# Local attention scores with a contraction of 128 partitions instead of 32

## The diff under test

The tiles q, k and qs get 128 partitions. Each of the four groups of eight channels starts on a multiple of 32 partitions, and the 24 partitions behind it are zero. GpSimd clears q and VectorE clears k in the first block. The number of columns, the number of instructions in the loop and the bytes of the spreads are as before. The staging copies and the clearing of `qs` span 128 partitions.

```diff
-        q = sb("q0", [4 * CQ, B, WP, WP], F32R)
-        k = sb("k0", [4 * CQ, B, WP, WP], F32R)
+        q = sb("q0", [P, B, WP, WP], F32R)
+        k = sb("k0", [P, B, WP, WP], F32R)
...
                 pool.memset(inside[:], 0.0).then_inc(ins_set, 1)
+                pool.memset(q[:].bitcast(F32), 0.0)
                 pool.wait_ge(ins_set, 1)
                 pool.memset(inside[:, PAD:PAD + H, PAD:PAD + W], 1.0)
...
                 for t in (qk_h, qk_l):
                     dve.memset(t[:].bitcast(F32), 0.0)
+                dve.memset(k[:].bitcast(F32), 0.0)
...
         SPLIT = 9
+        GROUP = P // 4
...
         def spread_q(b, j, part):
-            return (flat(q[j * CQ:(j + 1) * CQ, b], part),
+            return (flat(q[j * GROUP:j * GROUP + CQ, b], part),
                     flat((qk_l if j >= 2 else qk_h)[b * CQ:(b + 1) * CQ], part))
...
         def spread_k(b, j, part):
-            return (flat(k[j * CQ:(j + 1) * CQ, b], part),
+            return (flat(k[j * GROUP:j * GROUP + CQ, b], part),
                     flat((qk_l if j % 2 else qk_h)[(B + b) * CQ:(B + b + 1) * CQ], part))
...
-        qs = sb("qs0", [4 * CQ, B, 2, 64], F32R)
+        qs = sb("qs0", [P, B, 2, 64], F32R)
```

## The computation

```python
q = conv1x1(x, Wq, bq).reshape(B, CQ, H * W)            # CQ = 8
k = unfold(conv1x1(x, Wk, bk))                          # 7 x 7 window, zero padding
v = unfold(conv1x1(x, Wv, bv))
energy = jnp.einsum('bcp,bckp->bpk', q, k)
attn = jax.nn.softmax(energy, axis=-1)
out = jnp.einsum('bpk,bckp->bcp', attn, v).reshape(B, C, H, W)
return gamma[0] * out + x
```

## Where the time went without the edit

| What | Value |
|---|---|
| Time, median of 3 runs (lowest, highest) | 1820.73 us (1816.75, 1822.96) |
| The profiled execution: its time, its span | 1826.48 us, 1824.7 us |
| TensorE (PE) busy | 1587.7 us, 87% of the span |
| VectorE (DVE), ScalarE (ACT), GpSimd (POOL) busy | 1272.3, 1029.5, 999.6 us |
| Mean granted TensorE clock over the span | 0.871 |
| Granted TensorE clock from 35 to 190 us | 0.50 |
| Granted TensorE clock from 20 to 33 us | 1.00 |

### Its profile

One profiled execution on the slowest core, in us unless ns is written; L12 is line 12 of the kernel. 1 busy time (PEld: TensorE's weight loads), 2 busy tenths in 40 slices (PEclk: granted clock), 3 DMA queues, 4 the chain that ended last, 5 costly groups with the idle time before them and its releaser, 6 DMA issues. The chain is left out here.

```text
span 1824.7 us, 22178 instructions
## 1 busy us (share of the span) xinstructions
PE 1587.7 (87%) x7236; PEld 1244.4 (68%) x7236; DVE 1272.3 (70%) x1921; ACT 1029.5 (56%) x1590; POOL 999.6 (55%) x769
## 2 busy tenths in 40 slices
PE   7999998998999999899989999967798648777775
PEld 4888677897898889888978888845343225444442
DVE  4555586876776677677768758643576468999995
ACT  2222466666667567667667667731453655555554
POOL 3000368866874876587678657610395015655552
PEclk8555898998999899899989989988797558999988
DMA  3100000000000000000000000000000000000000
GB/s 62 23 0 0 1 1 1 1 1 14 1 1 14 1 1 1 14 1 1 1 14 1 1 14 1 1 13 0 0 1 1 0 0 1 1 1 0 1 1 26
DMA packets 7878, 9.85 MB, mean 5 GB/s; under 512 B 6224, under 2 KB 6496, under 8 KB 7264
## 3 DMA queue, kind: packets, MB, share of 16 engines
q1 hardware_dynamic: 7504, 7.01, 1.8%
q10 hardware_dynamic: 272, 1.55, 0.3%
HBM read 2.33 MB, written 1.18 MB: 2 GB/s over the span
## 5 line engine op out<-in xcount | busy, mean ns | idle before, releaser
L1160 POOL TENSOR_TENSOR hsum<-hsum,hi 128x768 f32<-128x768 f32 x252 | 463.1, 1838 | 117.7 <-ACT hi L945 86.1
L1071 DVE TENSOR_TENSOR lo<-PS,hi 128x768 fp32r<-128x768 f32 x324 | 308.3, 952 | 125.9 <-ACT hi L945 124.2
L1056 DVE TENSOR_REDUCE kmx<-PS 128x1 f32<-128x512 f32 (+1 forms) x540 | 331.8, 631 | 36.1 <-PE PS L775 32.5
L935 ACT ACTIVATE PS<-PS 128x768 f32<-128x768 f32 x324 | 258.6, 798 | 74.2 <-PE PS L802 74.1
L945 ACT CAST hi<-PS 128x768 fp32r<-128x768 f32 x324 | 259.1, 800 | 10.0
L801 PE MATMUL PS<-q_hl,k_hh 128*128 128x384 f32 x648 | 238.2, 368 | 27.7 <-DVE lo L1071 26.3
L1910 POOL TENSOR_TENSOR hc<-h,cs 128x768 f32<-128x768 f32 x96 | 175.3, 1826 | 132.0 <-DVE h L1871 126.7
L802 PE MATMUL PS<-q_hm,k_l 65*128 65x384 f32 x648 | 226.4, 349 | 0.0
L818 PE MATMUL PS<-hi,vw 128*128 128x384 f32 x648 | 225.7, 348 | 0.0
L819 PE MATMUL PS<-lo,vw 128*128 128x384 f32 x648 | 225.4, 348 | 0.0
L775 PE MATMUL PS<-k_hh,q_hl 128*128 128x512 f32 (+1 forms) x540 | 217.9, 404 | 2.8 <-DVE full L1110 2.1
(11 more groups left out here) (324 smaller groups left out, 2895.6 us busy)
## 6 DMA issues: line engine op xcount, KB each, us to landing
y<-y SPq DMA_DIRECT2D x6, 576.0 KB, 4.5
stream<-in_x ACTq DMA_DIRECT2D x1, 1152.0 KB
out<-res SPq DMA_DIRECT2D x3, 384.0 KB, 2.3
q<-qk_h SPq DMA_DIRECT2D x8, 45.6 KB
q<-qk_l SPq DMA_DIRECT2D x8, 45.6 KB
nat_conv<-in_L_conv_wc SPq DMA_DIRECT2D x2, 144.0 KB
k<-qk_h ACTq DMA_DIRECT2D x4, 45.6 KB
k<-qk_l ACTq DMA_DIRECT2D x4, 45.6 KB
```

What stands on the lines that cost most here:

```text
L935: act.activation(ps, ps, ACT.Exp).then_inc(S["pos"], 1)
L1056: dve.tensor_reduce(kmx[:, g % 2, t, w:w + 1], PS[:, bank(("key", g, j)), 0:min(512, N - 512 * w)], AX.X, ALU.max).then_inc(S["kred"], 1)
L1071: dve.tensor_tensor(lo[:, n % NLO, :, :], PS[:, BANK_S[n % 2]:BANK_S[n % 2] + 2, 0:CH], hi[:, n % NHI, :, :].bitcast(F32), ALU.subtract).t ...
L1160: pool.tensor_tensor(hsum[:, g % 2], before, hi[:, n % NHI].bitcast(F32), ALU.add).then_inc(S["acc"], 1)
```

## Timing with the edit

The kernel now needs 3.4% less time.

The kernel with the change takes 1759.77 us (median of 4 runs, 1753.09 to 1764.17), the kernel before, in the same comparison, 1818.79 us. The ratio is 0.966, 95% interval 0.963 to 0.970: 59 us faster. The forecast was 1783 us, 38 us faster than the kernel before, with 1768 us as the low end of the range.

A forecast was written before the change was run, and what follows sets the result against it. The prediction took TensorE, at a granted clock of 0.50, to set the pace of the loop's steps. Its sum was 1820.7 + 4.3 (first block) − 42 (faster steps) = 1783 us, range 1768 to 1828 us.

The forecast's parts named there:

- That contracted partitions count: TensorE's clock in the loop: with no 32-partition matmul in the densest part, it rises within the first few steps.
- The rival that the prediction named: Loop: weighings, keeping the array half idle, hold clock 0.50; only the memsets remain, 1825 us; no separate chance given.
- the price of the scores at a given clock: Scores matmuls in each loop step: they keep 432 columns, so their price at a given clock stays.
- the clock, once up, mostly stays: TensorE's clock in the loop: after rising it mostly stays up, over about 19 of 24 steps.
- the length of a step at full clock: Steady row-pair step of the loop: 4.3 us at full clock, 2.2 us less than before.
- the one microsecond: Loop step at full clock: scores and waits for VectorE and ScalarE, between 3.3 us and the estimated 4.3 us.
- The number of steps: Loop: about 19 of 24 steps gain 2.2 us each at full clock, 42 us in all.
- The memset of k: First block, VectorE: 4.98 us plus 0.56 us of issue before it, making the block 4.3 us longer.

## Looking back

### Why the prediction was right and wrong

**The main cause.** Local attention's loop of 24 steps ran at a granted clock of 0.50 (1.2 GHz) from about 34 us to its end at 190 us, though TensorE was busy almost without a break. With the scores' matmuls contracting 128 partitions, the clock goes up to 1.00 (2.4 GHz) at about 52 us, and a step takes 3.69 us in place of 6.54 us. The loop, from its first scores to the block behind it, went from 159.15 to 96.54 us. With the larger tiles and both memsets kept, but the four groups close together and the contraction put back to 32 partitions, the loop had steps of 6.54 us at 0.50 again and the kernel took 1835.83 us. The later start and the memsets are not enough for the gain, and the spacing of the groups is not needed (65 partitions with the groups close together took 1763.24 us).

The change does not keep the clock up, it lets it come back. Both kernels enter the loop at 1.00, and TensorE waits about 0.9 and 1.4 us there, for staged q and for the first exponential. Behind these waits the clock fell in both, at about 34 us before and at about 38 us after. In one execution with an extra matmul of four columns on 128 partitions in each step it did not fall at all, with the same waits (0.95 and 1.40 us); why not is not shown.

**That contracted partitions count: right in direction, coarser than forecast.** The prediction argued from a stretch late in the kernel: dense matmuls on 64 partitions ran for 13.76 us, all but their start at 0.50, and later ones on 128 brought 1.00. From this it expected that the clock would rise once no matmul on 32 partitions stood among the wide ones. It did. With 64 partitions in the scores the kernel took 1827.14 us, at 0.50 from about 39 us to the end of the loop; with 65 it took 1763.24 us, and the clock rose to 1.00 at about 46 us. In this loop the line runs between 64 and 65 contracted partitions. The rival that the prediction named, the weighings holding the clock at 0.50 whatever the scores contract, did not come: the same sixteen weighings stand in the loop at 1.00. The rule in the Trainium skill, "TensorE: Matmul & The Clock Gate", section What's actually happening, is that the clock is set by how busy TensorE has been recently. By busy time alone the old loop, with TensorE busy for 20.00 of 20.00 us from 100 to 120 us, would have been at full clock; the trace has it at 0.50, and the measurement decides.

**What the prediction did not see: the pauses.** It took the price of the scores at a given clock as unchanged, since their columns are the same. But between a matmul on up to 64 partitions and a wider one the next weights were not loaded under the running matmul: at the low clock that cost 0.33 and 0.52 us of idle weight load and 0.6 us of each step (6.54 us before, 5.94 us after, both at 0.50). Are these pauses, and not the thin columns, what held the clock down? With an extra matmul of four columns on 32 partitions in each step and the scores left on 128, a pause of 0.33 us and a step of 6.55 us were back, and still the clock rose, at about 86 us in the traced run of 1789 us. Of the other four runs three took 1756 to 1760 us and one 1791 us, none near 1820 us. With the scores on 32 or 64 partitions and no burst it rose in none of the traced executions, and none of the 18 runs with 32 or 64 partitions in the changed kernel took less than 1820 us. So changes of width in each step are not enough to keep the clock low; it takes the 864 thin columns, alone or together with the longer pause behind them. Which of the two is not shown, as thin columns without pauses could not be tried: the width brings both. Whether the pauses delayed the rise in the two slower runs is not shown either.

**That the clock, once up, mostly stays: right.** After, it is 1.00 in every window from 60 to 130 us. It did not need the change for that: with a single burst of six dense matmuls behind the first step of the kernel before, and the scores on 32 partitions as ever, the clock held 1.00 to the loop's end, and the kernel took 1764.75 us. The old loop could keep the full clock but not get it.

**The step that failed: the length of a step at full clock.** It was estimated at 4.3 us: 3.3 us for sixteen weighings and nine turns, by 0.13 us for each of these 25 instructions, and one microsecond for scores and waits. That was 2.2 us less than before. It is 3.69 us, 2.85 us less. The term that was mis-sized is the one microsecond. From the start of the scores to that of the weighings the trace has 121.51 − 121.03 = 0.48 us, and from there to the next scores, with all weighings, turns and waits, 124.72 − 121.51 = 3.21 us. So weighings, turns and waits together take a little less than the 3.3 us meant for the instructions alone, and the scores add half a microsecond. The waits on other engines overlap with TensorE's work more than allowed for. VectorE and ScalarE in one step of after:

```profile
83.61 1.36 DVE L515 COPY probT<-PS 108x512 f32<-108x512 f32 x2 [0.50 <-PE PS L454]
...
84.88 0.31 DVE L529 SCALAR_TENSOR_TENSOR stream<-PS,gamma,stream 128x96 f32 x1
...
85.18 0.58 DVE L504 CUSTOM_DVE_ANT_0 neg<-PS,mask 128x432 f32<-128x432 f32 x1
...
85.81 0.66 ACT L562 ACTIVATE prob<-neg,nmax 128x432 f32<-128x432 f32 x1 [2.27 <-DVE nmax L504]
...
86.61 1.32 PE L454 MATMUL PS<-ident,prob 128*108 128x128 f32 x8
...
87.30 1.36 DVE L515 COPY probT<-PS 108x512 f32<-108x512 f32 x2 [0.50 <-PE PS L454]
```

From copy to copy the chain goes copy, add, mask step, exponential, turn, and back: 87.30 − 83.61 = 3.69 us. VectorE idles 0.50 us in it. At full clock this ring sets the pace, and TensorE's weighings and pauses lie beside it: the kernel before with the burst, which keeps the pauses, has the same 3.69 us, and the one with a thin extra matmul in each step 3.70 us.

**The number of steps and the first block.** The prediction counted on full clock in about 19 of 24 steps. That was near: the clock came up in the third step, and 20 intervals from scores to scores were at full clock. 20 × 2.85 = 57 us, against the forecast's 19 × 2.2 = 42 us. Two intervals at 5.94 us give 1.2 us more, the first one, still ahead of the loop, 0.3 us, and the end behind the last scores, 7.34 us long in place of 11.54 us, 4.2 us: together the loop's 62.6 us. Of the 20 us that the loop gave beyond the forecast, some 12 us are the step length (19 × 0.6), 3 us the twentieth interval, and the rest is what the forecast left at nothing, the steps at low clock and the end of the loop.

The memset of k was priced at 4.98 us and took 4.92 us; with a longer pause ahead of it the first block ends 4.6 us later, where 4.3 us was forecast. The forecast was 1783 us, the measured time 1759.77 us, below the range's low end of 1768 us; the loop's 20 us are most of the miss. A further 4.2 us between the two profiled executions lie behind the loop, where nothing was changed; two executions of the kernel before differ by more (1812.59 to 1826.47 us).

### What to carry to other kernels

A TensorE that the profile shows fully busy can still run at half clock: read the granted clock beside the busy share, and where it stays at 0.50 look for matmuls that contract 64 partitions or fewer among wider ones. Contracting 65 or more, with zeros, costs no columns. In this kernel a single dense burst did nearly as well (1764.75 us), since holding the clock took less than getting it; the unchanged loop also entered at 1.00 and lost it behind two short waits, so the place where a clock falls deserves a look too. When a clock doubles, price the step by the longest ring through all engines, not by TensorE's instructions.

### What the runs showed of the hardware

- A loop with TensorE busy for 20.00 of 20.00 us stayed at 0.50 for some 155 us with scores on 32 partitions, and the same loop held 1.00 once a burst of 6.79 us had raised it.
- With 64 contracted partitions the loop stayed at 0.50, with 65 it rose to 1.00, where the added partition held only zeros.
- A change between a matmul on 32 or 64 partitions and one on 108 or 128 left the weight load idle for 0.33 and 0.52 us at half clock, 0.17 and 0.30 us at full clock. With 65 partitions there was none.
- A matmul of four columns on 32 partitions in each step had a pause of 0.33 us ahead of it at half clock and none behind it, and a step of 6.55 us, where the loop without it had 5.94 us; a part of this is the extra instruction. The same matmul on 128 partitions, seen at full clock only, had no pause.
- The clock fell from 1.00 to 0.50 at the start of the loop, behind waits of TensorE of about 0.9 and 1.4 us, in seven of the eight traced executions; in the eighth it held 1.00 with the same waits.
